# Transposes in squares of 32 on VectorE in place of TensorE transposes, and gated products one block later

**Trace summary.** The page is one execution under the profiler, slowest core; times in us unless marked ns, Lnnn a source line. Parts: engine busy times, 40 slices in busy tenths (PEclk is TensorE's granted clock), DMA queues, the critical chain, the costliest instruction groups (busy, mean ns, idle before and its releaser), DMA issues.

```text
span 72.6 us, 1064 instructions
## 1 busy us (share of the span) xinstructions
PE 69.3 (95%) x401; PEld 62.1 (86%) x401; DVE 41.1 (57%) x108; ACT 26.1 (36%) x64; POOL 0.8 (1%) x8
## 2 busy tenths in 40 slices
PE   5999999999999999999999999999999999999960
PEld 2389899999999999999998988888888887889940
DVE  0094489999999800199009999946159960303200
ACT  5270866995896233332253000005050000305020
POOL 4000000000000000000000000000000000000000
PEclk9999999999999999999999999999999999999999
DMA  0999999995000000000000000000009600000942
GB/s 7 315 330 311 399 311 311 360 409 160 0 0 0 0 0 0 0 9 9 0 0 0 0 0 0 0 0 0 0 0 337 236 15 0 0 0 0 353 152 72
DMA packets 3717, 7.43 MB, mean 102 GB/s; under 512 B 544, under 2 KB 800, under 8 KB 3712
## 3 DMA queue, kind: packets, MB, share of 16 engines
q1 hardware_dynamic: 3712, 7.37, 29.1%
HBM read 5.27 MB, written 2.10 MB: 101 GB/s over the span
## 4 chain that ended last, share of the span: by engine, by line
PE 95%; ACT 1%; issue 0%
PE ps L484 93%; PE ps L529 1%; PE ps L516 1%; ACT xy L301 1%
## 5 line engine op out<-in xcount | busy, mean ns | idle before, releaser
L484 PE MATMUL ps<-x_hi,mn_hi 128*128 128x512 f32 (+1 forms) x36 | 13.5, 375 | 0.0
L484 PE MATMUL ps<-x_hi,mn_lo 128*128 128x512 f32 (+1 forms) x36 | 13.2, 367 | 0.0
L484 PE MATMUL ps<-x_lo,mn_hi 128*128 128x512 f32 (+1 forms) x36 | 13.2, 366 | 0.0
L484 PE MATMUL ps<-mn_lo,x_hi 128*128 128x296 f32 x32 | 9.5, 298 | 0.0
L484 PE MATMUL ps<-mn_hi,x_lo 128*128 128x296 f32 x32 | 9.5, 298 | 0.0
L484 PE MATMUL ps<-mn_hi,x_hi 128*128 128x296 f32 x32 | 9.5, 298 | 0.0
L484 PE MATMUL ps<-r_hi,l_hi 128*128 128x288 f32 (+1 forms) x32 | 7.9, 340 | 0.0
L484 PEld LDWEIGHTS ps<-x_hi,mn_lo 128*128 128x128 f32 x36 | 6.8, 188 | 1.2
L484 PEld LDWEIGHTS ps<-x_lo,mn_hi 128*128 128x128 f32 x36 | 6.8, 189 | 1.0
L484 PEld LDWEIGHTS ps<-x_hi,mn_hi 128*128 128x128 f32 x36 | 6.8, 188 | 1.0
L484 PE MATMUL ps<-r_lo,l_hi 128*128 128x288 f32 (+1 forms) x32 | 7.6, 329 | 0.0
(11 more groups left out here) (77 smaller groups left out, 107.1 us busy)
## 6 DMA issues: line engine op xcount, KB each, us to landing
xy<-in_x SPq DMA_DIRECT2D x8, 256.0 KB, 4.9
out<-xy SPq DMA_DIRECT2D x7, 256.0 KB, 2.5
lr_raw<-in_lr SPq DMA_DIRECT2D x3, 592.0 KB, 5.8
lr_raw<-in_lr0r SPq DMA_DIRECT2D x1, 320.0 KB, 3.1
lr_raw<-in_lr0f SPq DMA_DIRECT2D x1, 272.0 KB, 2.8
aw_raw<-in_aw SPq DMA_DIRECT2D x1, 272.0 KB, 5.2
b_raw<-in_b SPq DMA_DIRECT2D x1, 256.0 KB, 3.5
out<-xy SPq DMA_DIRECT2D x2, 128.0 KB, 1.7
```

Source lines behind the costliest of these rows:

```text
L484: return nc.tensor.matmul(to, stationary, moving, start=start, stop=stop)
```

**Old kernel.**

| | before |
|---|---|
| median of 3 runs | 74.16 us (73.99 to 74.37) |
| profiled execution: its own time | 74.36 us |
| profiled execution: span | 72.6 us |
| TensorE matmuls busy | 69.3 us (95%) |
| VectorE busy | 41.1 us (57%) |
| ScalarE busy | 26.1 us (36%) |
| granted TensorE clock | 1.0 of full speed throughout |
| chain that ended last | TensorE 95%, ScalarE 1% |
| ScalarE copy of 128x512, mean | 594 ns (high part of lowT), 553 ns (output copy) |

**Computes.**

```python
# x: (32, 32, 512); one language id and one labeler id per sequence
logits = x @ Wr.T + 5.0 * one_hot(language, 8)
topw, topi = top_k(logits, 2)
gates = sum(one_hot(topi, 8) * softmax(topw)[..., None])
h = einsum('btd,erd->bter', x, A)                       # 8 x 16 ranks
x = x + x @ W0.T + 2.0 * einsum('bter,bte,eor->bto', h, gates, B)
low = einsum('bsi,bir->bsr', x, lora_A[labeler])        # 32 ranks
x = x + x @ W1.T + 0.5 * (low @ lora_B_w.T)
```

**Modification.** The sixteen TensorE transposes (eight of the gated ranks, eight of the labelers' sums) go away. VectorE transposes squares of 32 by 32 instead, each instruction taking 32 partitions and the same 32 columns of four tiles: 16 instructions per half for the gated ranks, 4 per half for the sums. ScalarE and VectorE split the result from SBUF instead of from an accumulator bank; the high part of the sums, which used to be one copy of 96 partitions, is two copies of 32. The order of work changes on VectorE (the gates of the second half come before the split of the first half's ranks, `transpose_hg(1)` follows the labelers' sums of the first half) and on TensorE (`low_gates(1)` follows `wide(K)`). The loads of the weights wait for other loads than before.

```diff
             sp.dma_start(lr_raw[:, 1, :], lr[0]).then_inc(lr_in[1], 16)
-            sp.wait_ge(first_in, 16)
+            sp.wait_ge(rest_in, 16)
             sp.dma_start(lr_raw[:, 2, :], lr[1]).then_inc(lr_in[2], 16)
-            sp.wait_ge(rest_in, 16)
+            sp.wait_ge(lr_in[1], 16)
             sp.dma_start(lr_raw[:, 3, :], lr[2]).then_inc(lr_in[3], 16)
-            sp.wait_ge(lr_in[1], 16)
             sp.dma_start(b0_raw[:, :, :], b0).then_inc(b0_in, 16)
+            sp.wait_ge(lr_in[2], 16)
...
             def hgT_half(c):
-                act.wait_ge(hgT_done, c + 1)
-                hi(hgT_hi[:, c, :], bank[4 + c], hgT_hi_ok)
+                act.wait_ge(hgT_ok, (c + 1) * (P // SQ) * (ER // SQ))
+                hi(hgT_hi[:, c, :], hgT_raw[:, c, :], hgT_hi_ok)
             def lowT_half(c):
-                act.wait_ge(lowT_done, c + 1)
-                hi(lowT[:, c, :], bank[4][0:3 * R1, :], lowT_hi_ok)
+                act.wait_ge(lowT_ok, (c + 1) * P // R1)
+                hi(lowT[0:R1, c, :], lowT_raw[:, c, :], lowT_hi_ok)
+                hi(lowT[R1:2 * R1, c, :], lowT_raw[:, c, :], lowT_hi_ok)
...
+            def transpose_hg(c):
+                s = slice(c * TPC, (c + 1) * TPC)
+                dve.wait_ge(hg_ok, c + 1)
+                for b in range(ER // SQ):
+                    to = hgT_raw[b * SQ:(b + 1) * SQ, c, :].rearrange("r (j q t) -> r j q t", j=TPC, t=SQ)
+                    cols = slice(hg_cols.start + b * SQ, hg_cols.start + (b + 1) * SQ)
+                    for q in range(P // SQ):
+                        dve.transpose(to[:, :, q, :], hb[q * SQ:(q + 1) * SQ, s, cols]).then_inc(hgT_ok, 1)
...
                 dve.wait_ge(low_ok, c + 1)
-                dve.tensor_copy(low_x3[:, s, :, :], ...).then_inc(low_x3_ok, 1)
+                to = lowT_raw[:, c, :].rearrange("r (j q t) -> r j q t", j=TPC, t=R1)
+                for q in range(P // R1):
+                    dve.transpose(to[:, :, q, :], low[q * R1:(q + 1) * R1, s, :]).then_inc(lowT_ok, 1)
...
             top_two(0)
             gate(0)
+            transpose_hg(0)
+            top_two(1)
+            hgT_half(0)
+            gate(1)
             pick_x(0)
-            hgT_half(0)
-            top_two(1)
-            gate(1)
             pick_x(1)
...
             pick_labeler(0)
             lowT_half(0)
+            transpose_hg(1)
             hgT_half(1)
...
-            transpose_hg(0)
             wide(0)
             low_gates(0)
...
             experts_out(2)
-            transpose_low(0)
-            transpose_hg(1)
             wide(3)
             experts_out(3)
...
             for n in range(K):
                 labelers_out(n)
-            low_gates(1)
             pe.wait_ge(out_ok[0], 1)
             wide(K)
+            pe.wait_ge(low_g_ok, TPC)
+            low_gates(1)
             experts_out(K)
             pe.wait_ge(out_ok[1], 1)
             wide(K + 1)
             experts_out(K + 1)
-            transpose_low(1)
```

More of the change, by code:

```diff
@@ L49, in build @@
     HALF = N // 2
+    SQ = 32
     WARMUPS, SHORT_WARMUPS = 7, 2
-    assert D == 512 and N == 512 and ER == P and E == 8 and RW - CUT <= N
+    assert D == 512 and N == 512 and ER == P and E == 8 and R1 == SQ and RW - CUT <= N
     with ExitStack() as ctx:
@@ L73, in build @@
         hgT_hi, hgT_lo = sb("hgT_hi", [ER, CH, N], F32R), sb("hgT_lo", [ER, CH, N], F32R)
+        hgT_raw = sb("hgT_raw", [ER, CH, N])
         lowT = sb("lowT", [3 * R1, CH, N], F32R)
@@ L103, in build @@
         low = sb("low", [P, TILES, R1])
-        low_x3 = sb("low_x3", [P, TILES, 3, R1])
+        lowT_raw = sb("lowT_raw", [R1, CH, N])
         ps = ctx.enter_context(nc.psum_tensor("ps", [P, 8, N], F32))
@@ L170, in build @@
         gate_hot_ok, hot_w_ok, gates_ok, hg_ok = sem("gate_hot_ok"), sem("hot_w_ok"), sem("gates_ok"), sem("hg_ok")
-        hgT_done, hgT_hi_ok, hgT_lo_ok = sem("hgT_done"), sem("hgT_hi_ok"), sem("hgT_lo_ok")
-        low_done, low_x_ok, low_g_ok, low_ok, low_x3_ok = (sem("low_done"), sem("low_x_ok"), sem("low_g_ok"),
-                                                           sem("low_ok"), sem("low_x3_ok"))
+        hgT_ok, hgT_hi_ok, hgT_lo_ok = sem("hgT_ok"), sem("hgT_hi_ok"), sem("hgT_lo_ok")
+        low_done, low_x_ok, low_g_ok, low_ok = sem("low_done"), sem("low_x_ok"), sem("low_g_ok"), sem("low_ok")
+        lowT_ok, lowT_hi_ok, lowT_lo_ok = sem("lowT_ok"), sem("lowT_hi_ok"), sem("lowT_lo_ok")
         low_half_ok, low_sum_ok = sem("low_half_ok"), sem("low_sum_ok")
-        lowT_done, lowT_hi_ok, lowT_lo_ok = sem("lowT_done"), sem("lowT_hi_ok"), sem("lowT_lo_ok")
         wide_done, out_ok, stored = sem("wide_done"), [sem(f"out_ok{n}") for n in range(CH * K + 1)], sem("stored")
@@ L422, in gate @@
                                   gates[:, s, :].unsqueeze(3).to_broadcast([P, TPC, E, R0]), ALU.mult).then_inc(hg_ok, 1)
+            def transpose_hg(c):
[6 more added lines that the diff above has]
+                        dve.transpose(to[:, :, q, :], hb[q * SQ:(q + 1) * SQ, s, cols]).then_inc(hgT_ok, 1)
             def hgT_half(c):
                 dve.wait_ge(hgT_hi_ok, c + 1)
-                lo(hgT_lo[:, c, :], bank[4 + c], hgT_hi[:, c, :], hgT_lo_ok)
+                lo(hgT_lo[:, c, :], hgT_raw[:, c, :], hgT_hi[:, c, :], hgT_lo_ok)
             def pick_x(c):
@@ L449, in pick_labeler @@
                 dve.wait_ge(low_ok, c + 1)
-                dve.tensor_copy(low_x3[:, s, :, :], low[:, s, :].unsqueeze(2).to_broadcast([P, TPC, 3, R1])).then_inc(low_x3_ok, 1)
+                to = lowT_raw[:, c, :].rearrange("r (j q t) -> r j q t", j=TPC, t=R1)
+                for q in range(P // R1):
+                    dve.transpose(to[:, :, q, :], low[q * R1:(q + 1) * R1, s, :]).then_inc(lowT_ok, 1)
             def lowT_half(c):
-                dve.wait_ge(lowT_hi_ok, c + 1)
-                rows = slice(2 * R1, 3 * R1)
-                lo(lowT[rows, c, :], bank[4][rows, :], lowT[rows, c, :], lowT_lo_ok)
+                dve.wait_ge(lowT_hi_ok, 2 * c + 1)
+                lo(lowT[2 * R1:3 * R1, c, :], lowT_raw[:, c, :], lowT[0:R1, c, :], lowT_lo_ok)
             def out_copy(n):
@@ L511, in narrow @@
                 last.then_inc(h_done, 1)
[L513 to L517, removed]
             def low_gates(c):
@@ L524, in low_gates @@
                     mm(bank[4 + i][:, 0:LR], hgT_lo[:, c, blk(i)], cd[:, 0, D:RW], stop=True).then_inc(low_done, 1)
[L526 to L530, removed]
             def wide(n):
@@ L627, in _ @@
                 narrow(t)
-            pe.wait_ge(ident_set, 2)
             pe.wait_ge(cd_hi_ok, 2)
             pe.wait_ge(cd_lo_ok, 2)
-            transpose_hg(0)
             wide(0)
@@ L646, in _ @@
             pe.wait_ge(b1_lo_ok, 1)
-            pe.wait_ge(lowT_hi_ok, 1)
+            pe.wait_ge(lowT_hi_ok, 2)
             pe.wait_ge(lowT_lo_ok, 1)
@@ L661, in _ @@
             experts_out(K + 2)
-            pe.wait_ge(lowT_hi_ok, 2)
+            pe.wait_ge(lowT_hi_ok, 4)
             pe.wait_ge(lowT_lo_ok, 2)
```

**Outcome.** The kernel now needs 8.7% more time.

| | before | after |
|---|---|---|
| median | 74.16 us (73.99 to 74.37, 6 runs) | 80.92 us (80.27 to 82.06, 6 runs) |
| ratio to before | | 1.0871 (95%: 1.0831 to 1.091) |
| time that differences are taken from | 74.16 us | 80.60 us |
| profiled execution: its own time | 74.36 us | 80.47 us |
| profiled execution: span | 72.6 us | 78.7 us |

A forecast was written before the change was run, and what follows sets the result against it. TensorE was taken to set the end: 1.7 us gained from transposes against a 2.5 us wait behind VectorE's squares made it 0.8 slower, with perhaps 0.1 back from the loads: 74.9 us, range 73.6 to 76.8.

The forecast's parts named there:

- For 128 elements that makes 0.20; I take 0.21 for a square: VectorE's squares of 32 partitions by 128 elements: 0.21 us each, estimated from four 128x512 subtractions taking 2.49 us.
- output bank 0 free at 54.8: Second half: VectorE's squares done at about 53.5, then two ScalarE copies of 0.6 us each free the bank.
- is just ready when wide(0) ends: First half: sixteen squares end at about 37.3, so the ranks' high-low split makes TensorE wait for nothing after wide(0).
- The second wait: TensorE ahead of wide(4): done with the labelers at 52.3, it waits 2.5 us for bank 0 and ScalarE's output copy.
- The gain of 1.7 us from the transposes: TensorE: removing all sixteen transposes, in their three places, gains about 1.7 us, every bit of it on the path.
- The new order of the loads may give 0.1 back: Weight loads: their new order may recover 0.1 us of the 0.8 us predicted slowdown.
- 36 squares: VectorE: the cost comes from 36 added squares of 32 partitions by 128 elements.
- start at 33.95: VectorE, first half: the sixteen squares run from 33.95, where the labelers' mask started, to about 37.3.
- The other side, a square at 0.13 and 73.2 us: VectorE: squares cost 0.13, output copy free at 53.1, wait 0.8, time about 73.2 us; faster was given 0.22.

**Why the prediction was wrong.**

The prediction said slower, 74.9 us in a range of 73.6 to 76.8. The kernel took 80.92 us against 74.16. The direction and the place of the longer wait held, the size did not.

**What caused the slowdown.** VectorE took over 40 transposes of 32 partitions. 36 of them lie on one chain, unbroken but for 0.70 us, from the first half's gates to the release of output bank 0, which the first output block of the second half needs. Each begins on other partitions than the one in front, waits for its end, and so costs 0.333 us: 5.32 us for sixteen. TensorE went on at 58.46, 4.8 us later than before at the same place of its program (53.62). The low clock behind that wait added 1.7 us, and TensorE's missing transposes of the last part gave 0.4 back: 6.1, the whole difference of the profiled spans. With sixteen squares per half that write where they read, still 16 and still 32 partitions, the kernel took 76.24 us. With four instructions of 128 partitions it took 72.7 us, less than before the change, in the same order of work. Both leave a part of the layout out: their squares land in other places than the products need.

**The failed step: "For 128 elements that makes 0.20; I take 0.21 for a square".** The 0.20 was worked out from four subtractions on the same 128 partitions that overlapped, each starting before the one in front had ended. In rows of three transposes of 128 columns, those in place started 0.19 to 0.23 us apart, so the price was right for squares that stay. With the input or output moving to another group of 32 partitions it was 0.33. That is 0.12 too little, 36 times: 4.4 us of chain. The Trainium skill states this in "VectorE: DVE Perf Modes", section "Two Vector instructions with no wait between them": a VectorE instruction whose input or output begins in another group of 32 partitions than the last input from, or output into, the same memory starts only when all earlier ones have finished. The measured 0.20 and 0.33, and for copies 0.10 to 0.14 in place and 0.25 moving, agree. The prediction had output bank 0 free at 54.8, and TensorE went on at 58.46: that is 3.7 of the 5.6 us that the forecast was short of the profiled execution (80.47 us).

**The first half's high-low split of the ranks "is just ready when wide(0) ends" (TensorE's first output block): wrong by the same term.** Sixteen squares ended at 38.9, not 37.3, and TensorE waited 2.0 us. In the end this wait cost nothing by itself, as VectorE's chain did not wait for TensorE there and came later still.

**No term for the clock.** The prediction let TensorE wait 2.5 us at no price beyond the wait. Behind the waits the granted clock fell to about 0.53 for some 3.5 us. With throwaway matmuls through the first wait and most of the second the clock stayed up and the kernel took 78.79 us, 1.8 less than the 80.60 of the full change. The fall behind the second wait (1.7 us in the profile) is that loss.

**The second wait: mechanism right, size 2.5 against 2.9.** It did come through ScalarE, whose program has the copy of the ranks ahead of the output copy. That the sizes are close is luck: bank 0 came free 3.6 us later than forecast, and TensorE itself arrived at 55.6 instead of 52.3, held up by its first wait and the first fall of the clock. With the output copy put first, the first output block of the second half started at once and the kernel took 78.22 us, and TensorE then waited 1.8 us for the gated ranks.

**The gain of 1.7 us from the transposes: borne out, as far as the runs can tell.** The kernel with four tall squares per half took 72.7 us against 74.08 measured beside it, 1.4 us less, and moving the labelers' sums alone gave 73.01 us, 1.1 us less for eight transposes.

**"The new order of the loads may give 0.1 back": not seen.** Alone it gave 74.03 against 74.08 us.

**Two readings that were off and cost little.** The prediction counts 36 squares as all that VectorE gets; there are 40, and the last four, the second half's sums, lie behind the chain that it added up. It has the labelers' mask of before start at 33.95, where the row says 33.83; the squares started at 33.59.

**The other side, a square at 0.13 and 73.2 us.** It did not occur: no transpose of 128 columns started less than 0.19 us behind its neighbour.

Open is what decides whether the clock falls behind a given wait. A wait of 2.0 us was followed by a fall in the profile of the full change and not in that of the kernel with the output copy put first, whose program is the same up to there. Of the six runs of the full change five had the mean clock of two falls (0.957) and one that of a single fall (0.978, 80.27 us). A wait of 2.8 us was not followed by a fall in the profiled run with the squares that write where they read. Not tested is the change with the old orders of work kept on all engines, so how much of the loss those would have saved is not shown.

**What to carry to other kernels.**

Price a row of small VectorE instructions by rows that change partitions in the same way, not by neighbours that stay in place; better still, lay the work out so that one instruction takes all 128 partitions. Taking 1.7 us off the bottleneck engine pays only where the chain that replaces it ends before its use: moving eight transposes, with 2 us of slack behind them, gave 1.1 us; moving the other eight as well, with none, left the kernel 6.4 us slower than before. A wait that opens on TensorE should be priced at its length and, as a risk, at the low clock behind it.

**What the runs showed of the hardware.**

- VectorE transposes of 128 float32 columns start about 0.20 us apart on the same partitions, with 32 as with 128, and 0.33 apart when input or output begins in another group of 32. Either move is enough. Copies: 0.10 to 0.14 and 0.25.
- A transpose instruction of 128 partitions does the work of four of 32: four of them took 0.89 us, sixteen of 32 partitions 5.32 us.
- The granted clock of TensorE fell after it had gone back to work, not in the wait: it worked from 41.03 at full clock, was down from 42.6 to about 46, and came back while it worked on. After the second wait it went on from 58.46 and was down from 59.7 to about 63.
- VectorE at full load did not lower TensorE's clock: with TensorE kept at work through its first wait and most of its second, it stayed at 1.0 in four runs of four.
